# Turned branches on PE, ACT and DVE, and moved steps around them, in a graph layer kernel

### What is the reference?

```python
# first layer
dn = de = jnp.diag(adj)
A0 = adj with a zero diagonal
edge_output = gru(A0 @ x, x, edge weights)
def head(W, a):
    hW = x @ W
    hp, hm = (A0 > 0) @ hW, (A0 < 0) @ hW
    e_plus = leaky_relu(concat([hp, hm], 1) @ a)[:, 0]
    e_minus = leaky_relu(concat([hm, hp], 1) @ a)[:, 0]
    att = where(A0 > 0, e_plus[None, :], NEG_INF)
    att = where(A0 < 0, e_minus[None, :], att)
    return (softmax(att, axis=1) * A0) @ hW
support = (head 0 + head 1 + head 2) / 3
node_output = gru(support, x, node weights)
x = layernorm(x + de[:, None] * edge_output + dn[:, None] * node_output)
# second layer
h = x @ W.T + b
A = adj + eye
r = A.sum(axis=1) ** -0.5
x = layernorm(x + (r[:, None] * A * r[None, :]) @ h)
```

### What was edited?

On PE, ACT and DVE the test of the flag is turned round, so that `fast` is the first body and `general` the `Else` part; SP and POOL keep theirs. In `fast`, ACT takes one more column sum ahead of the first edge candidate and the sum of tile 13 ahead of the logarithm; the third edge chunk is finished on ACT and almost finished on DVE ahead of the blocks; PE's last gate of the second chunk goes ahead of turning the logarithms. The second layer's last 6 (before: last 4) row blocks are left to the five pieces. POOL signals each of the first four diagonal blocks by itself. Two weights are transposed on the host, and PE starts with 8 instead of 10 warm-up products.

```diff
-WARM_UP = 10
+WARM_UP = 8
...
+CHUNK_CONV = 10
...
-        prep_loads = [(gatWT, t["gat_WT"].rearrange("h k f -> k h f")), (gata, t["gat_aT"])]
+        prep_loads = [(gatWT, t["gat_WT"]), (gata, t["gat_aT"])]
...
+            def block_diagonal(slot, b):
+
+                d = ring[:, slot, b * BANK + b * P:b * BANK + (b + 1) * P]
+                return nc.gpsimd.tensor_tensor(d, d, offdiag[:, :], ALU.mult)
+
             def square_diagonal(slot, g):
 
                 for b in range(BPG):
-                    d = ring[:, slot, b * BANK + b * P:b * BANK + (b + 1) * P]
-                    last = nc.gpsimd.tensor_tensor(d, d, offdiag[:, :], ALU.mult)
+                    last = block_diagonal(slot, b)
                 return last
 
             pool.wait_ge(loads[RING], 16 * SQUARE_LOADS)
-            square_diagonal(RING, 0).then_inc(S["diag_ready"], 1)
+            for b in range(BPG):
+                block_diagonal(RING, b).then_inc(S["first_diag"], 1)
...
-            act.dma_start(gatW[:, :, :], t["gat_W"].rearrange("h k f -> k h f")).then_inc(S["gat_in"], 16)
+            act.dma_start(gatW[:, :, :], t["gat_W"]).then_inc(S["gat_in"], 16)
...
                 edge_out(0, "RHI")
-                early_sums(3, 4)
+                early_sums(3, 5)
                 edge_candidate(0)
                 edge_out(0, "Z")
-                early_sums(4, 8)
+                early_sums(5, 8)
                 sums_tile(12)
+                sums_tile(13)
                 edge_out(1, "R")
                 log_exp(0)
...
                 edge_candidate(1)
-                sums_tile(13)
-                edge_out(2, "RHI")
+                edge_out(2)
+                edge_candidate(2)
                 other_depths(0)
                 block_exp(0)
-                edge_out(2, "Z")
                 other_depths(1)
                 block_exp(1)
-                edge_candidate(2)
...
-            with act.If(flagged(act) > 0):
+            with act.If(flagged(act) < 1):
+                fast()
+            with act.Else():
                 general()
-            with act.Else():
-                fast()
...
                     if j == BPG * c:
-                        dve.wait_ge(S["diag_ready"], c + 1)
+                        if c:
+                            dve.wait_ge(S["diag_ready"], c)
+                        else:
+                            dve.wait_ge(S["first_diag"], BPG)
...
                 edge_mixed(1)
+                edge_gated(2)
+                edge_change(2)
                 depths(0)
                 depths(1)
...
-                    if b == 0:
-                        edge_gated(2)
                     if b == 1:
-                        edge_change(2)
-                    if b == 2:
                         edge_mixed(2)
...
+                    final_stats(first, last)
                     for g, (start, end) in enumerate(GROUPS[:-1]):
                         if SHIFT_BEHIND[g] == n:
                             shift_piece(g, start, end)
-                    final_stats(first, last)
...
-            with dve.If(flagged(dve) > 0):
+            with dve.If(flagged(dve) < 1):
+                fast()
+            with dve.Else():
                 general()
-            with dve.Else():
-                fast()
...
-                else:
-                    pe.wait_ge(S["diag_ready"], 1)
                 for b in range(BPG):
+                    if g == 0:
+                        pe.wait_ge(S["first_diag"], b + 1)
...
-                edge_gates(1, "HI")
+                edge_gates(1, "HIZ")
                 turn_lse()
-                edge_gates(1, "Z")
...
-                for n in range(EARLY_CONV * NC, TAIL_CONV * NC):
+                for n in range(EARLY_CONV * NC, CHUNK_CONV * NC):
...
-                    for jb in range(TAIL_CONV, NB):
+                    for jb in range(CHUNK_CONV, NB):
...
-            with pe.If(flagged(pe) > 0):
+            with pe.If(flagged(pe) < 1):
+                fast()
+            with pe.Else():
                 general()
-            with pe.Else():
-                fast()
...
-        "gat_W": C(L0_gnn_gat_W), "gat_WT": C(np.asarray(L0_gnn_gat_W).transpose(0, 2, 1)),
+        "gat_W": C(np.asarray(L0_gnn_gat_W).transpose(1, 0, 2)), "gat_WT": C(np.asarray(L0_gnn_gat_W).transpose(2, 0, 1)),
```

More of the change, by code:

```diff
@@ L349, in build @@
             column_mm column_scaled column_ready extreme extreme_mm bound term_step term_exp terms_ready flag_step flagged
-            diag_ready ns_mm edge_mm edge_read edge_vec edge_cand
+            first_diag diag_ready ns_mm edge_mm edge_read edge_vec edge_cand
             warm_ready xT_in0 xT_in1 xT_in2 xT_in3 x_first gat_in gat_mm gat_out first_sum early_sum count_ready
```

### What does the profiler show before the change?

How to read it: one execution, slowest core, us unless ns; L and a number is a source line. 1 busy time by engine, 2 the same in 40 slices (tenths; PEclk the granted TensorE clock), 3 DMA queues, 4 the chain that set the end, 5 groups by cost and what they waited for, 6 DMA issues and landing times.

```text
span 391.1 us, 3698 instructions
## 1 busy us (share of the span) xinstructions
PE 369.5 (94%) x1238; PEld 168.8 (43%) x1238; DVE 249.5 (64%) x468; ACT 277.4 (71%) x338; POOL 25.7 (7%) x31
## 2 busy tenths in 40 slices
PE   7999999897989898999999999999999999999991
PEld 3543434442444333444444444444444544555560
DVE  0353535033346999986899989999794855374054
ACT  3685698264778899999999999999996660401016
POOL 1100000100000000400000500003100001001012
PEclk9999999998999999999999999999999999999998
DMA  7999999998685023124545553242002239553003
GB/s 240 376 412 422 422 366 343 399 412 344 240 308 215 0 108 107 58 67 172 215 178 167 191 217 107 107 137 102 6 0 107 109 117 411 199 226 121 0 0 107
DMA packets 25197, 76.61 MB, mean 196 GB/s; under 512 B 2977, under 2 KB 9298, under 8 KB 19026
## 3 DMA queue, kind: packets, MB, share of 16 engines
q1 hardware_dynamic: 23618, 75.68, 51.1%
q10 hardware_dynamic: 1552, 0.63, 0.6%
HBM read 75.22 MB, written 1.07 MB: 195 GB/s over the span
## 4 chain that ended last, share of the span: by engine, by line
PE 42%; ACT 26%; issue 11%; DVE 10%; DMA 7%; ACTq 2%; POOL 1%; POOLq 0%; DVEq 0%
PE ps L2053 13%; ACT arena L837 11%; PE ps L2001 11%; ACT arena L830 10%; PE ps L1853 10%; DMA ring<-in_adj 4%; DVE arena L1411 3%; ACT arena L748 3%; PE ps L1875 3%; DVE arena L1397 2%; DMA ring<-in_adjT 2%; PE ps L2016 1%; PE ps L2018 1%; ACTq L724 1%; DMA arena<-lse_rows 1%
## 5 line engine op out<-in xcount | busy, mean ns | idle before, releaser
L2001 PE MATMUL ps<-arena 128*128 128x512 f32 x384 | 171.3, 595 | 5.3 <-DVE arena L1411 5.2
L1411 DVE TENSOR_TENSOR arena<-arena,ring 128x1536 f32<-128x1536 f32 x64 | 112.5, 1757 | 9.3 <-ACT arena L837 9.2
L2001 PEld LDWEIGHTS ps<-arena 128*128 128x128 f32 x384 | 71.8, 190 | 96.9 <-issue 79.6
L837 ACT ACTIVATE arena<-arena 128x1536 f32<-128x1536 f32 x64 | 94.7, 1480 | 5.6 <-DVE arena L1397 2.2
L830 ACT ACTIVATE arena<-arena,neg_depth 128x512 f32<-128x512 f32 x116 | 77.3, 709 | 9.8 <-PE ps L2001 9.1
L2053 PE MATMUL ps<-ring,supT 128*128 128x512 f32 (+1 forms) x160 | 58.1, 507 | 0.0
L1397 DVE TENSOR_SCALAR arena<-arena,neg_depth 128x512 f32<-128x512 f32 x76 | 36.3, 492 | 13.6 <-PE ps L2001 11.4
L1853 PE MATMUL ps<-ring,x_nat 128*128 128x512 f32 x96 | 43.3, 600 | 0.1
L2053 PEld LDWEIGHTS ps<-ring,supT 128*128 128x128 f32 x160 | 29.9, 190 | 24.7 <-issue 23.4
L752 ACT ACTIVATE arena<-ring 128x2048 fp8e4<-128x2048 f32 x16 | 29.8, 1901 | 10.3 <-DVE ring L1157 10.3
L1160 DVE TENSOR_SCALAR arena<-ring 128x2048 bf16<-128x2048 f32 x16 | 19.6, 1227 | 19.3 <-PE ps L1864 19.0
(11 more groups left out here) (160 smaller groups left out, 286.9 us busy)
## 6 DMA issues: line engine op xcount, KB each, us to landing
ring<-in_adjT SPq DMA_DIRECT2D x48, 1024.0 KB, 7.1
ring<-in_adj SPq DMA_DIRECT2D x16, 1024.0 KB, 9.9
arena<-lse_rows SPq DMA_DIRECT2D x4, 768.0 KB, 6.0
xT<-in_xT SPq DMA_DIRECT2D x4, 256.0 KB, 5.6
arena<-in_diag_row SPq DMA_DIRECT2D x4, 256.0 KB, 6.2
x_nat<-in_x SPq DMA_DIRECT2D x1, 768.0 KB, 14.4
out<-arena SPq DMA_DIRECT2D x1, 512.0 KB, 3.3
x_nat<-in_x SPq DMA_DIRECT2D x1, 256.0 KB, 8.4
```

The source lines that it names most:

```text
L837: nc.scalar.activation(weights[:, b % ESLOT, :, :], weights[:, b % ESLOT, :, :], ACT.Exp, scale=-1.0).then_inc(S["exp_block"], 1)
L1411: V.tensor_tensor(weights[:, e, :, :], weights[:, e, :, :], adj_block.unsqueeze(1).broadcast_to([P, HEADS, BANK]), ALU.mult).then_inc(S["w ...
L2001: last = mm(ps[:, acc_bank(c), :], gat_x[:, j, h, :], weights[:, j % ESLOT, h, :], start=j == 0 and h == 0, stop=j == NB - 1 and h == HEAD ...
```

### How long did it take before?

| what | before |
|---|---|
| median of 3 runs | 393.87 us (393.49 to 394.55) |
| profiled execution, own time | 392.86 us |
| its span | 391.1 us |
| PE busy | 369.5 us (94%) |
| ACT busy | 277.4 us (71%) |
| DVE busy | 249.5 us (64%) |
| POOL busy | 25.7 us (7%) |

### Did it help?

The kernel now needs 1.1% less time.

The changed kernel takes 388.73 us (387.95 to 390.72) against 393.75 us of the kernel before beside it: a ratio of 0.9888, with a 95% interval of 0.9861 to 0.9915. It is 5.0 us faster. The profiled execution spans 386.1 us, 4.9 us less than before.

The account below looks back on a forecast made before the run. One chain through ACT, PE's denominators, the logarithm and a memory round trip bounds the start, then ACT, then PE near 270 us. 2.0 + 1.9 - 0.6 = 3.3 us gain: 390.6 us, range 387.6 to 393.8.

Parts of the forecast that it names:

- the idle times at the branches would go: At the branch: turned tests remove most of the idle 4.65 us on ACT, 2.21 us on PE, 6.35 us on DVE.
- a gain at the start of the blocks would reach the end: Block loop: ACT sets the pace until PE near 270 us, so what the loop gains at its start reaches the end.
- some 2 us of PE's 2.21 us of idle time would go straight through: Before the logarithm: DVE waits 4.89 us for PE's denominators, so PE's saving passes on to the memory round trip: 2.0 us.
- the signals for the single diagonal blocks: First diagonal, at the start of the blocks: counted as nothing.
- ACT's saving left room for the column sum moved ahead of the logarithm: ACT between branch and logarithm: its 4 us saved leave room for the moved column sum.
- the three engines' savings could be added up one by one: Behind the branch: PE's saving counted as some 2 us of gain, ACT's 4 us as room for the moved sum.
- taking the edge cell out of the first blocks: First blocks: spares ACT a 0.64 us operation and the 1.29 us wait ahead of it, about 1.9 us.
- the jump at the end: Kernel end: DVE's jump over the general body partly sticks out beside the 3.41 us store; charged 0.6 us.
- The strongest way to end slower: Gaps stay because reading the flag costs, moved sum delays logarithm about 2 us, end jump adds 2 us: 396 us; slower 0.13.

### Why was the prediction right in direction and range, and where its sum was off?

The main cause of the 5.0 us is the three turned branches together. Alone, put into the kernel before, they gave 389.30 us (ratio 0.9904, interval 0.9862 to 0.9946), a gain of 4.3 us; all the moved steps without them gave 393.05 us (0.9986, interval 0.9954 to 1.0018). What the moved steps add on top of the branches, 389.30 against 388.73 us, is inside the intervals. The forecast split its gain otherwise: some 2 us for the branches and 1.9 us for the edge cell moved out of the first blocks.

- **That the idle times at the branches would go** was right. In the trace of before ACT stood for 4.65 us behind its branch, DVE for 6.35 us and PE for 2.21 us; in the changed kernel it is nothing, 0.60 us and nothing. The Trainium skill says, on the page Runtime: NRT & Kernel Launch, in Instruction fetch mechanics, that instructions are fetched ahead in sequence, and that a taken branch out of the fetched window has to wait for a fetch. The traces agree: the gap follows the order of the bodies on that engine in every run, and so do the transfers of code (a 16 KB one at PE's branch, at 89.56 to 89.86 us, only in the three kernels whose PE has `fast` second). The page gives no size for it; here it was 2.2 us to 6.4 us.

- **That a gain at the start of the blocks would reach the end** was right. The changed kernel is 5.46 us ahead at the exponential of block 16 and still 5.46 us ahead at the last product.

- **That some 2 us of PE's 2.21 us of idle time would go straight through to the logarithms' round trip through memory** was the step that took the wrong engine. The logarithm waited for ACT first, and for PE only once ACT and DVE were early: in the kernel before DVE, with PE's denominators done, waited 1.03 us for ACT, and in the changed kernel 3.28 us. The denominators came 5.2 us earlier, not 2. PE had lost 2.21 us standing and then 1.47 us more at a granted clock of 0.50 (six gate instructions took 2.46 and 1.91 us before, 1.88 and 1.02 us after). It also came to its branch 1.6 us earlier, and 1.2 us of this come from the signals for the single diagonal blocks, which the forecast counted as nothing: PE's product follows the start of the first block by 0.51 us in all five traced kernels with these signals and by 1.74 to 1.75 us in the four without. The logarithm came only 2.93 us earlier, and the exponential of block 0 3.17 us. That this is near the 2.0 us of the sum is in part luck, for it came through ACT and DVE as much as through PE.

- **That ACT's saving left room for the column sum moved ahead of the logarithm** was wrong for the logarithm. In the changed kernel DVE had the logarithm's input ready and waited 3.28 us for ACT, whose sums waited 3.0 us in all for tiles. With that sum put back the logarithm began 1.42 us earlier, of which 0.5 us was a lead that this execution already had at its branch, and the kernel took 387.49 us. At the exponential of block 0 nothing but the 0.5 us was left, so the trace shows no cost of the sum beyond the logarithm. Issuing the loads 4 us earlier, by turning SP's branch too, moved the logarithm by only 0.2 us (some 0.5 us, counted from the branch); the transfers, at 385 to 430 GB/s throughout, are then the limit.

- **That the three engines' savings could be added up one by one** was implied, and wrong. ACT and DVE turned without PE gave 392.98 us (0.9988), because DVE waited 8.21 us for PE's denominators. ACT and PE turned without DVE gave 394.31 us (1.0023), because ACT waited 5.77 us for DVE's gate. PE turned with all moved steps gave 393.51 us (1.0016), because PE waited 5.13 us for the logarithm. Of the versions tried, only all three gave the gain. PE and DVE without ACT was not tried.

- **That taking the edge cell out of the first blocks was worth 1.9 us** was right in mechanism and small: between the exponentials of blocks 0 and 2 the lead grows from 3.17 to 5.66 us, by 2.49 us. The forecast counted one operation of 0.64 us on ACT and a wait of 1.29 us; a second operation of 0.67 us moved as well. It was not free, however: the same work now stands ahead of block 0. With the three branches alone, and the edge cell still in the blocks, the lead is 4.83 us at block 0 and stays there.

- **That the jump at the end would cost 0.6 us** came out in size, but not on the way that was forecast. The forecast saw DVE's jump stick out. DVE came to the final barrier 3.4 us after its last operation, at 384.62 us, but SP, waiting for the last store, was not done before 385.75 us. What grew is that store: SP waited 2.3 us for it to land, against 1.7 us before, and so 4.91 us of PE's 5.46 us are left at the end of the span. From the last product to the end it is 9.38 us in the two kernels without any turned branch and 9.90 to 10.74 us in the six with one to three of them turned. Transfers of code for the jumps fall in this stretch (five behind 380 us in the changed kernel, none there in the kernel before); that they delay the store is possible, and not shown. With SP's branch turned as well, the jump did stick out: SP took 2.47 us to the final barrier instead of 0.13 us, and the span was 2.8 us longer though the last product ended 0.22 us earlier.

- **The strongest way to end slower**, that reading the flag is what costs and the gaps would stay, is refuted by the gaps that went. The moved sum did delay the logarithm, by some 0.9 us, but the blocks lost nothing by it that the trace shows.

The sum by the trace is 3.17 us at block 0 and 2.49 us in the first blocks, less 0.2 us at the second chunk and 0.5 us at the end: 4.9 us, where 3.3 us was forecast.

### What carries over to other kernels?

Put the body that runs right behind the test, on every engine whose chains meet behind the branch, and turn them together: some of them alone may show nothing, as each of three partial versions did here, though all three engines together gave 4.3 us. Leave an engine that ends last as it is, if the jump would stand behind its last wait. Before work is moved into a gap that is about to close, look whether its loads are there: a column sum moved ahead of the logarithm waited for its tile and delayed the logarithm by some 0.9 us.

### What did the runs show of the hardware?

A branch to the body that stands second left each engine idle for a different time: 2.2 us on PE, 3.5 to 4.7 us on ACT, 4.9 to 6.4 us on DVE, and 5.2 us on SP in the changed kernel (from its compare at 93.46 us to the next load at 98.70 us; in the run with SP turned, 0.84 us, nearly all of it a wait for a column sum). The traces show the code being loaded behind such a branch: two transfers of 8 KB for each of ACT, DVE and SP, one of 16 KB for PE. A stand of 2.2 us on PE was followed in two of three profiled executions by a stretch at 1.2 GHz (a granted clock of 0.60 on average from 92 to 96 us in one, 0.50 from 94 to 96 us in the other), and in the third by none, so the cost of a short stall on PE can be more than the stall.
